# Moving the weight folds of a latent-attention kernel ahead of its first attention

**Profiler page.** How to read it: one execution, slowest core, us unless ns; L and a number is a source line. 1 busy time by engine, 2 the same in 40 slices (tenths; PEclk the granted TensorE clock), 3 DMA queues, 4 the chain that set the end, 5 groups by cost and what they waited for, 6 DMA issues and landing times.

```text
span 1562.6 us, 35876 instructions
## 1 busy us (share of the span) xinstructions
PE 1283.7 (82%) x12848; PEld 772.3 (49%) x12848; DVE 1114.2 (71%) x1856; ACT 983.6 (63%) x1931; POOL 774.9 (50%) x408
## 2 busy tenths in 40 slices
PE   6677777888777778789997788888888888889996
PEld 4344444455444445445545355555545554554553
DVE  6677777777788778535558678778887888735555
ACT  5677777677777778411125688888888888731111
POOL 3367777766566666201001467667776767600000
PEclk9799998888899999899998899999999999999998
DMA  5587878787777779730011487878777877961000
GB/s 177 138 146 152 184 152 175 142 181 148 148 155 155 155 150 151 123 146 1 14 68 35 79 158 143 154 138 159 151 153 137 160 144 146 154 160 47 14 13 27
DMA packets 635622, 196.65 MB, mean 126 GB/s; under 512 B 613040, under 2 KB 622384, under 8 KB 634800
## 3 DMA queue, kind: packets, MB, share of 16 engines
q1 hardware_dynamic: 635568, 195.95, 60.7%
HBM read 37.36 MB, written 7.50 MB: 29 GB/s over the span
## 4 chain that ended last, share of the span: by engine, by line
issue 30%; PE 29%; DVE 16%; ACT 11%; SPq 8%; POOL 3%; DMA 3%; DVEq 0%; ACTq 0%; POOLq 0%
DVE nmax L945 6%; PE ps L1270 6%; ACT ps L711 5%; ACT work L718 4%; PE ps L1255 4%; SPq L375 4%; PE ps L1259 4%; PE ps L1258 4%; SPq L372 3%; DVE work L1001 3%; DMA big<-in_wqp 2%; PE ps L1301 2%; PE ps L1167 2%; PE ps L1303 2%; PE ps L1302 2%
## 5 line engine op out<-in xcount | busy, mean ns | idle before, releaser
L945 DVE TENSOR_REDUCE nmax<-ps 128x1 f32<-128x1024 f32 (+7 forms) x512 | 367.5, 749 | 173.4 <-PE ps L1259 172.8
L711 ACT ACTIVATE ps<-ps,nmax 128x1024 f32<-128x1024 f32 (+7 forms) x512 | 365.5, 715 | 165.0 <-DVE nmax L945 164.6
L1001 DVE SCALAR_TENSOR_TENSOR work<-ps,work 128x1024 f16<-128x1024 f32 (+1 forms) x320 | 356.8, 1115 | 49.4 <-ACT work L718 42.8
L511 POOL TENSOR_TENSOR work<-work,sin_d 64x1024 f32<-64x1024 f32 x62 | 146.0, 2355 | 356.9 <-DVE work L965 315.3
L718 ACT ACTIVATE work<-ps 128x1024 f16<-128x1024 f32 (+1 forms) x320 | 300.1, 938 | 36.2 <-ACT ps L711 0.4
L1255 PE MATMUL ps<-akT,work 128*128 128x512 f16 (+3 forms) x768 | 258.9, 337 | 46.7 <-DVE work L1001 37.1
L1258 PE MATMUL ps<-akT,work 128*128 128x512 f16 (+3 forms) x768 | 258.2, 336 | 0.0
L1259 PE MATMUL ps<-akT,work 128*128 128x512 f16 (+3 forms) x768 | 258.0, 336 | 0.0
L1301 PE MATMUL ps<-lat,work 128*128 128x64 f16 x2304 | 240.9, 195 | 15.4 <-DMA work<-work 4.9
L1302 PE MATMUL ps<-lat,work 128*128 128x64 f16 x2304 | 240.9, 195 | 0.0
L1303 PE MATMUL ps<-lat,work 128*128 128x64 f16 x2304 | 240.9, 195 | 0.0
(11 more groups left out here) (161 smaller groups left out, 2155.0 us busy)
## 6 DMA issues: line engine op xcount, KB each, us to landing
work<-work SPq DMA_TRANSPOSE x640, 3.2
big<-in_wot SPq DMA_DIRECT2D x14, 512.0 KB, 4.4
big<-in_x SPq DMA_DIRECT2D x4, 1024.0 KB, 6.5
work<-in_x SPq DMA_DIRECT2D x8, 512.0 KB, 5.2
work<-split_weights SPq DMA_DIRECT2D x2, 2048.0 KB, 13.7
out<-work SPq DMA_DIRECT2D x8, 512.0 KB, 2.8
big<-in_wqn SPq DMA_DIRECT2D x14, 256.0 KB, 2.8
work<-split_weights SPq DMA_DIRECT2D x2, 1184.0 KB, 8.3
```

The source lines that it names most:

```text
L711: ins = act.activation(scores_of(e)[:, lo:hi], scores_of(e)[:, lo:hi], ACT.Exp, bias=nmax[:, k:k + 1], accum_out=rsum[:, a, i:i + 1])
L945: ins = dve.tensor_reduce(nmax[:, k:k + 1], scores_of(e)[:, lo:hi], AX_X, ALU.max, negate=True)
L1001: dve.scalar_tensor_tensor(out=parts[j][:, cols:2 * cols], in0=scores_of(e)[:, 0:cols], scalar=PSCALE, in1=parts[j][:, 0:cols], op0=ALU.mu ...
```

**Starting point.**

| what | busy us or value | share of the span |
|---|---|---|
| TensorE (PE) matmul | 1283.7 | 82% |
| VectorE (DVE) | 1114.2 | 71% |
| ScalarE (ACT) | 983.6 | 63% |
| GpSimd (POOL) | 774.9 | 50% |
| ScalarE, one 128x512 value fold to its high part (L672) | 612 ns | |
| VectorE, one 128x512 low part (L934) | 692 ns | |
| ScalarE, one 128x1024 copy (L718) | 938 ns | |
| all DMA between 10 and 20 us | 356 GB/s | |

**Task.**

```python
q = _rms_norm(x @ wq_a.T, q_norm_w) @ wq_b.T              # 192 -> 32 x (128 nope + 64 rope)
kv = x @ wkv_a.T                                          # 64 latent + 64 rope
kv_up = _rms_norm(kv_c, kv_norm_w) @ wkv_b.T              # 64 -> 32 x (128 keys + 128 values)
scores = (einsum('bshd,bthd->bhst', q_nope, k_nope) + einsum('bshd,btd->bhst', q_pe, k_pe)) * scale
probs = softmax(where(causal, scores, min))
out = einsum('bhst,bthd->bshd', probs, v) @ wo.T
# around it: x = x + ln(attention(ln(x))); x = x + ln(ffn(ln(x)))
```

**Patch.** All sixteen rounds are unrolled ahead of the first attention: round 0 before the second group's projections, round 1 between the two groups' transposed latents, the rest after the first two queries. Four staging areas take turns, and two pairs of PSUM banks (2 and 3, 4 and 5). The rope columns of the query weights are loaded in one piece and split in bulk. The loads of the feed-forward weights come after the last fold.

```diff
+def fold_bank(u):
+    return 2 if u > 1 and u % 2 == 0 else 4
+
+def project_bank(j):
+    return 4 + (j + 2) % GROUP
...
-    early = [fold_staging(*carve(half, SEQ, SEQ)) for half in carve(work, *[2 * SEQ] * EARLY)]
+    staging = [fold_staging(x[:, at:at + STAGE]) for x, at in (
+        (big, FREE), (big, FREE + STAGE), (work, 4 * SEQ), (work, 12 * SEQ))]
+    wqp = work[:, 8 * SEQ:12 * SEQ].rearrange("p (t h c) -> p t h c", t=2, c=KL)
...
@@ SyncE
+        def load_fold(u):
+            if u >= STAGES:
+                sp.wait_ge(wov_folded, u - STAGES + 1)
+            for dst, src in zip(staging[u % STAGES], (io["wqn"], io["wk"], io["wv"], io["wot"])):
+                sp.dma_start(dst[:, :, :], src[:, u * FOLD:(u + 1) * FOLD, :]).then_inc(fold_loaded[u % STAGES], 16)
...
         load_x(0, 1)
-        for u in range(EARLY):
-            load_fold(u, early[u], early_loaded)
+        for u in range(2):
+            load_fold(u)
+        sp.dma_start(wqp[:, :, :, :], io["wqp"][:, :, :, :]).then_inc(wqp_loaded, 16)
+        for u in range(2, FOLDS):
+            load_fold(u)
+        sp.wait_ge(a_ak_lo, NT)
+        sp.wait_ge(wov_folded, FOLDS)
         for dst, src in ((wb_raw, io["wb"]), (war_raw, io["war"])):
             sp.dma_start(tiles(dst, KC), by_chunk(src)).then_inc(ffn_w_loaded, 16)
-        sp.wait_ge(a_ak_lo, NT)
-        load_fold(EARLY, late, late_loaded)
...
                 if kind == "S":
-                    if fold and a == 1:
-                        if n == 0:
-                            sp.wait_ge(late_lo, p * 2 + 2)
-                        load_part(p + (EARLY + 1), n)
-                        n += 1
                     turn_parts(b, p, first, e)
...
@@ ScalarE
             turned_rows(t + 1)
             if t:
                 last_scale(t // NGROUP * NPG - 1)
+            else:
+                act.wait_ge(qscale_made, 1)
+                fold(0)
+                rope_weights()
             projections(t + 1, 1, xn)
             turned_latents(t, 0)
             query_latents(t + 1, 1)
+            if t == 0:
+                fold(1)
             turned_latents(t + 1, 1)
+        def rope_weights():
+            act.wait_ge(wqp_loaded, 16)
+            for t, dst in ((0, wq0h), (1, wq1)):
+                ins = act.activation(dst.rearrange("p (h c) -> p h c", c=P)[:, :, KL:P], wqp[:, t, :, :], ACT.Copy,
+                                     scale=qscale[:, t:t + 1])
+            ins.then_inc(wqp_hi, 1)
+
+        def fold(u):
+            bank = fold_bank(u)
+            act.wait_ge(q_folded, u + 1)
+            for t, dst in ((0, wq0h), (1, wq1)):
+                dst = dst[:, u * FOLD * P:(u + 1) * FOLD * P].rearrange("p (h c) -> p h c", h=FOLD)
                 got = ps[:, bank, t * FOLD * KL:(t + 1) * FOLD * KL].rearrange("p (h c) -> p h c", h=FOLD)
                 act.activation(dst[:, :, 0:KL], got, ACT.Copy, scale=qscale[:, t:t + 1])
+            act.wait_ge(wov_folded, u + 1)
+            act.activation(wov_h[:, u, :], ps[:, bank + 1, :], ACT.Copy, scale=WSCALE).then_inc(fold_hi, 1)
...
             first_query(b)
+            if b == 0:
+                for u in range(2, FOLDS):
+                    fold(u)
             each_pair(act, b, lambda *of: pair(b, *of))
...
@@ VectorE
+                fold(0)
...
+            latents(t, 0)
+            if t == 0:
+                rope_weights()
+            latents(t + 1, 1)
+            turned_latents(t, 0)
+            if t == 0:
+                fold(1)
+            turned_latents(t + 1, 1)
+        def rope_weights():
+            dve.wait_ge(wqp_hi, 1)
+            for t, hi, lo, rows in ((0, wq0h, wq0l, slice(0, P)), (1, wq1, wq1, low)):
+                hi, lo = (x[rows, :].rearrange("p (h c) -> p h c", c=P)[:, :, KL:P] for x in (hi, lo))
+                ins = dve.scalar_tensor_tensor(out=lo, in0=wqp[rows, t, :, :], scalar=qscale[rows, t:t + 1], in1=hi,
+                                               op0=ALU.mult, op1=ALU.subtract)
+            ins.then_inc(wqp_lo, 1)
+
+        def fold(u):
+            bank = fold_bank(u)
+            dve.wait_ge(fold_hi, u + 1)
+            for t, hi, lo, rows in ((0, wq0h, wq0l, slice(0, P)), (1, wq1, wq1, low)):
+                hi, lo = (x[rows, u * FOLD * P:(u + 1) * FOLD * P].rearrange("p (h c) -> p h c", h=FOLD)[:, :, 0:KL]
+                          for x in (hi, lo))
+                got = ps[rows, bank, t * FOLD * KL:(t + 1) * FOLD * KL].rearrange("p (h c) -> p h c", h=FOLD)
+                dve.scalar_tensor_tensor(out=lo, in0=got, scalar=qscale[rows, t:t + 1], in1=hi,
+                                         op0=ALU.mult, op1=ALU.subtract)
+            dve.scalar_tensor_tensor(out=wov_l[:, u, :], in0=ps[:, bank + 1, :], scalar=WSCALE, in1=wov_h[:, u, :],
+                                     op0=ALU.mult, op1=ALU.subtract).then_inc(fold_lo, 1)
...
             rotate(b)
+            if b == 0:
+                for u in range(2, FOLDS):
+                    fold(u)
             each_pair(dve, b, lambda *of: pair(b, *of))
...
@@ TensorE
             turn_rows(t + 1)
+            if t == 0:
+                fold(0)
             project(t + 1)
             turn_latents(t)
             if t == 0:
+                fold(1)
             turn_latents(t + 1)
 
+        def fold(u):
+            wqn, wk, wv, wot = staging[u % STAGES]
+            bank = fold_bank(u)
+            if u < 2:
+                pe.wait_ge(a_rms, u + 1)
+            else:
+                pe.wait_ge(fold_lo, max(u - 1, 2))
+            pe.wait_ge(fold_loaded[u % STAGES], (u // STAGES + 1) * 64)
             for t in range(2):
                 for h in range(FOLD):
                     ins = pe.matmul(ps[:, bank, (t * FOLD + h) * KL:(t * FOLD + h + 1) * KL],
                                     wqn[:, h, t * P:(t + 1) * P], wk[:, h, :], start=True, stop=True)
+            ins.then_inc(q_folded, 1)
             for h in range(FOLD):
+                ins = pe.matmul(ps[h * KL:(h + 1) * KL, bank + 1, :], wv[:, h, :], wot[:, h, :], start=True, stop=True)
+            ins.then_inc(wov_folded, 1)
...
             query(0, FIRST_BANK[0], half_filled)
+            query(1, FIRST_BANK[1])
             if b == 0:
-                pe.wait_ge(fold_lo, EARLY)
-            query(1, FIRST_BANK[1])
+                for u in range(2, FOLDS):
+                    fold(u)
             each_pair(pe, b, lambda *of: pair(b, *of))
```

More of the change, by code:

```diff
@@ L37 @@
 FOLD = 2
-EARLY = 2
-LATE = NH // FOLD - EARLY
+FOLDS = NH // FOLD
+STAGES = 4
 PROJ = QL + KL + ROPE
@@ L61 @@
 SUMS_AT = {"pe": (6, 9), "act": (6, 8), "dve": (7, 9)}
-FOLD_AT = {"pe": (1, 3), "act": (1, 3), "dve": (2, 4)}
 FIRST_BANK = (0, 6)
-SUMS_BANK, FOLD_BANK = 7, 6
-EARLY_BANK = 4
+SUMS_BANK = 7
+def fold_bank(u):
+    return 2 if u > 1 and u % 2 == 0 else 4
+def project_bank(j):
+    return 4 + (j + 2) % GROUP
 def n_scores(e):
@@ L198, in build, with fold_staging @@
     wp_raw = akT[:, 3 * SEQ:].bitcast(F32)[:, 0:KC * PROJ]
[L202 to L205, removed]
-    early = [fold_staging(*carve(half, SEQ, SEQ)) for half in carve(work, *[2 * SEQ] * EARLY)]
+    def fold_staging(area):
+        wqn, wk, wv, wot = carve(area, FOLD * 2 * P, FOLD * KL, FOLD * KL, FOLD * HID)
+        return tiles(wqn, FOLD), tiles(wk, FOLD), tiles(wv, FOLD), tiles(wot, FOLD)
+    STAGE = FOLD * (2 * P + 2 * KL + HID)
+    FREE = NT * HID + GROUP * HID * 2 + NT * PROJ + GROUP * 3 * P + 4 * GROUP * (ROPE // 2)
+    staging = [fold_staging(x[:, at:at + STAGE]) for x, at in (
+        (big, FREE), (big, FREE + STAGE), (work, 4 * SEQ), (work, 12 * SEQ))]
+    wqp = work[:, 8 * SEQ:12 * SEQ].rearrange("p (t h c) -> p t h c", t=2, c=KL)
+    assert FREE + 2 * STAGE <= PAIRS * SEQ
     def of_pairs(half, first, cols):
         return halves[half][:, first * BANK:first * BANK + cols]
-    late = fold_staging(*(of_pairs(half, PAIRS - 2, SEQ) for half in range(2)))
     def pair_of_parts(half, first, n, cols):
@@ L252, in build @@
     x_loaded = [sem(f"x_loaded{g}") for g in range(NGROUP)]
-    early_loaded, late_loaded, we_loaded, wp_scaled, split_step = map(sem, (
-        "early_loaded", "late_loaded", "we_loaded", "wp_scaled", "split_step"))
+    wqp_loaded, we_loaded, wp_scaled, split_step = map(sem, (
+        "wqp_loaded", "we_loaded", "wp_scaled", "split_step"))
+    fold_loaded = [sem(f"fold_loaded{n}") for n in range(STAGES)]
     pool_step, ident_made, consts_made, eps_made, qscale_made, wp_split, ffn_w_split = map(sem, (
         "pool_step", "ident_made", "consts_made", "eps_made", "qscale_made", "wp_split", "ffn_w_split"))
-    q_folded, wov_folded, fold_hi, fold_lo = map(sem, ("q_folded", "wov_folded", "fold_hi", "fold_lo"))
+    q_folded, wov_folded, fold_hi, fold_lo, wqp_hi, wqp_lo = map(sem, (
+        "q_folded", "wov_folded", "fold_hi", "fold_lo", "wqp_hi", "wqp_lo"))
     a_dve, a_act, a_var, a_rstd, a_xn, a_xT, a_xT_hi, a_xT_lo = map(sem, (
@@ L311, in each_pair @@
     def each_pair(eng, b, run):
```

(123 more changed lines are left out.)

11 lines of the change are left out of this document (2 added, 9 removed).

**Outcome.** The edit saved 2.7% of the run time.

| | before | after |
|---|---|---|
| device time, median | 1555.03 us (1551.18 to 1559.9) | 1512.04 us (1506.1 to 1522.12) |
| ratio after to before | | 0.9729 (0.9659 to 0.9798) |
| profiled execution | 1564.35 us, span 1562.6 | 1516.89 us, span 1515.0 |

The kernel before was timed once more beside the kernel after, which moves its median from 1552.01 to 1555.03. Its profiled execution lies 9.3 us above that median and the profiled one of the kernel after 4.9 above its own, so the medians differ by 43.0 us and the two traces by more.

A forecast was written before the change was run, and what follows sets the result against it. It took the first attention to be paced by the fold inside its pairs, on TensorE's path ahead of the next scores. Sum: 1552 - 78 + 42 + 6 = 1522 us; predicted 1521 us, 1502 to 1542.

The forecast's parts named there:

- The balance it named: Whole kernel: 78 us won from 14 pairs of the first attention, 42 us of rounds and 6 us of rope paid.
- this stall: First attention's folding pairs: TensorE sits until VectorE has written the low halves, last operation 1.9 us, ahead of next scores.
- 78 of them: First attention: of the 86.5 us over the second attention's 31 steps, 78 us return when folds leave 14 pairs.
- the splits and stores of the feed-forward weights: First attention: these GpSimd splits and their stores stay there, so not all 86.5 us return.
- twelve rounds of 3.5: Between first queries and first scores: fourteen folds added, two hidden under the first query's rotation, leaving 12 rounds, 42 us.
- the bulk rope split and its load: Inside the projections: about 4 us each on ScalarE and VectorE, partly hidden; 6 us with the wait for the load.
- The forecast's 3.1 us: Rounds ahead of the first attention: TensorE's share of a fold; with handoffs a round costs about 3.5 us.
- the way to the other side: Lower clock or loads: rounds 6.5 us, rope wait 15, pairs stay at 34; ends near 1602 us; slower: 0.07.
- the staging loads, which by the forecast would keep up: Rounds in front: loads of some 0.9 MB a round should keep up, as the trace moves 356 GB/s.

**Why the prediction was right, and where its steps were wrong.**

The forecast was 1521 us, within 1502 to 1542, and faster; 1512.04 was measured, 0.9729 (0.9659 to 0.9798) of before. The balance it named holds: the folds leave 14 pairs of the first attention and come back as rounds in front of it, and more is won than paid. Two of its steps did not hold.

**Why a fold inside a pair was dear.** The forecast said that TensorE stands still in a folding pair until VectorE has written the low halves, and that this stall, in TensorE's program ahead of the next scores, was the price. This step failed. **The main cause of the gain is that VectorE's five small splits left VectorE's program in the pairs (3.8 us a pair in the trace before, 4.4 in the runs that put them back), where they delayed the loop from scores to maximum to exponential to low part and back to the free score banks: put back beside TensorE's part, without any wait for them, they cost 85.2 us.** The 31 steps between the reciprocals that end the heads of the first attention show it. They took 573.6 us before and 483.7 after. With TensorE's part of the fold put back alone they took 479.9; with ScalarE's and VectorE's part and the waits too, 551.3; with the same work but no wait of TensorE for it, 562.6; with TensorE's part and VectorE's work but no wait, 565.1; with TensorE's part and ScalarE's work, 486.9 (one execution each). TensorE's long waits for the low halves in the kernel before, 39.6 us in twelve waits, were a place where the delay showed, not its source: without them the next queries waited, up to 4.6 us at a time. VectorE's own time is 13 times 4.4, or 57 us, and its work alone cost 85. The rest goes with TensorE: over the 31 steps the granted clock was 0.88 on the mean with VectorE's work, against 0.98 with TensorE's part alone, and the same matmuls took 457.8 us against 416.2. That link is read from the traces, no run isolated it.

**Rope columns and loads.** The work of ScalarE and VectorE with its waits cost 71.4 us over TensorE's part alone, and half of that is the rope columns: without their four operations in the pairs the 31 steps fell from 551.3 to 515.5 us. The five staging loads in the pairs added 17.2 us (551.3 to 568.5). Together the parts give 568.5 of the old 573.6.

**The gain's size.** The first attention's steps took 86.5 us more than the second's before. The forecast took 78 of them, as the splits and stores of the feed-forward weights stay in the first attention. They cost nothing that the rows show: without folds the first attention's 31 steps take 483.7 us, the second's 485.0. With the first pair and its fold counted, from the first maximum to the last reciprocal, the gain is 94.6 us; this term was undersized by 16.6.

**The price in front.** The forecast was 42 us for twelve rounds of 3.5, of which 3.1 were TensorE's and the rest handoffs, and 6 us for the bulk rope split and its load. Measured: +3.7 to the first queries and +48.1 from there to the first maximum. The size is near by luck, the reason was wrong. No handoff shows in the chain: TensorE folds back to back at a granted clock of 0.50, 3.81 us a round, after one round of 2.31. The forecast's 3.1 us came from a fold in a pair whose query part ran at the upper level (1.10 us at 1.00) and whose value part ran at the lower (1.98 us at 0.50); a round in front takes 2.1 us at the one or 3.81 at the other, and 3.5 lies between. TensorE folded without a gap when the level fell, but just before the twelve rounds it had waited 2.0 us for VectorE; in the traces that kept the upper level this wait was 0.9 and 1.0 us. What lowered it stays open. The forecast had named the lower level only as the way to the other side, with 6.5 us a round; TensorE's rows give 3.81 for it. With the same fold code, in the run with TensorE's part put back, the level stayed at the upper and the twelve rounds took 27.8 us, not 44.2; there TensorE waited 2.5 us for the staging loads, which by the forecast would keep up.

**The sum.** By the spans: +3.7 + 48.1 - 94.6 - 4.9 = -47.7 us, against -47.6 measured between the traces and -43.0 between the medians. The last -4.9 lies behind the first attention, in code that the change leaves alone; in all nine traces with the new front this stretch takes 893 to 897 us, against 901.8 in the one of before, and no run explains it. The forecast was -30: the gain was 16.6 larger, the price 3.8 larger than the forecast's 48.

**What to carry to other kernels.**

A small piece of work on an engine that is far from full can still cost more than its own length, if it stands in that engine's program between two steps of a loop that hands its banks from engine to engine; look at where it stands, not at the busy share alone. (No run moved the splits within the program, so that their place matters is argued from the waits.) A wait that stands in the chain names the engine that was late, and only a run that keeps the work and drops the wait tells whether the wait is the price. Work gathered ahead of the loop in one piece is paid at its own time, and that time has to be read at either level of TensorE's clock.

**What the runs showed of the hardware.**

A split of 64x128 values took VectorE 1.68 us with both tensors in SBUF and 0.36 with one of them in PSUM, and one of 128x128 took 1.37 and 0.34, in the pairs, beside a GpSimd that works on SBUF most of the time. In front, the bulk splits of 128x2048 and 64x2048 took little more, here in the kernel after (duration min/median/max in ns, first and last start):

```profile
L924 DVE SCALAR_TENSOR_TENSOR wq0l<-work,qscale,wq0h x1: 2346/2346/2346, 33.1 to 33.1; 128x2048 f16<-128x2048 f32 x1
L924 DVE SCALAR_TENSOR_TENSOR wq<-work,qscale,wq x1: 2448/2448/2448, 35.4 to 35.4; 64x2048 f16<-64x2048 f32 x1
```

GpSimd's small products in the same kernel, of which four ran from 35.2 to 39.0:

```profile
L531 POOL TENSOR_TENSOR big<-big,work x16: 446/456/2507, 23.3 to 806.1; 128x128 f32<-128x128 f32 x16
```

One of them took 2.51 us where the median is 0.46, beside the 2.45 us of the second bulk split. The sixteen rounds of rope splits thus cost VectorE 4.8 us in one piece; fourteen of them in the pairs, at the 3.05 us each of the run that put the fold back without its loads, would be 42.7. The Trainium skill, page "SBUF — State Buffer", section "Who interferes with whom", states that a VectorE instruction with two SBUF inputs contends with a GpSimd instruction that reads SBUF, and that the port pair they share is an exclusive lock. The trace agrees: the splits with an input in PSUM stayed at 0.34 to 0.36 us in the same pairs, and the long ones end with GpSimd's instruction. In the run that put the fold back without its loads, GpSimd's products ended at 300.89 and 302.87 us, and the two rope splits that had started while these ran, at 299.58 and 301.33, ended at 301.04 and 303.01.

TensorE was busy 10.00 of 10 us with float32 folds at a granted clock of 0.50, for 40 us on end, and in two other executions of this front the clock stayed at 1.00. The Trainium skill, page "TensorE: Matmul & The Clock Gate", section "Part 1: The HAM clock gate (the "warmup" mystery)", ties the lower level to an idle array and the upper to a busy one. By its busy share alone this front should have had the upper level; here the measurement decides. The executions at the lower level had waited 1.9 to 2.4 us for VectorE just before, those at the upper 0.9 and 1.0; whether that wait decided, and why the level stayed down over gap-free folds, stays open.
